# Scores issued one batch per slot, another order of work where the last group begins, and context loads on a second DMA queue

## The diff under test

Each slot computes the scores of one unit, u+3. In slot -1 VectorE takes the low part of unit 1's probabilities after the softmax of unit 2. In slot 56 VectorE adds the projection to `y` and takes the row statistics ahead of the softmax of unit 59, and GpSimd takes the power ahead of the low part of unit 58's probabilities. In slot 57 TensorE projects and turns the normalised rows before it attends, and ScalarE copies them earlier. The first four context tiles are issued from ScalarE; SyncE begins with the value weights.

```diff
+ACT_LOADS = 4
@@ scored_in(u)
-            return [v for v in (u + 3, u + 4) if unit(v)] if u % 2 else []
+            return [u + 3] if unit(u + 3) else []
@@ projects_first(u)
-            return u <= LAST and len(slot_products(u)) < 2
+            return u <= LAST + 1 and len(slot_products(u)) < 2
@@ SyncE
-            load_ctx(0)
             for c in range(C):
                 load_v(0, c)
-            for b in range(1, B):
+            for b in range(ACT_LOADS, B):
                 load_ctx(b)
@@ GpSimd, slots
+                if u == LAST:
+                    power(0, 1, 5)
                 if unit(u + 2) and u >= LAST:
                     pt_low(u + 2)
-                if LAST <= u < UNITS:
+                if LAST < u < UNITS:
                     power(u - LAST, 1, 4 + u - LAST + 1)
@@ ScalarE, start
+            for b in range(ACT_LOADS):
+                nc.scalar.dma_start(ctx_raw[:, b, :, :], ctx_t[b, :, :, :]).then_inc(ctx_in[b], 16)
             split_ctx(0)
@@ ScalarE, slots
+                if u == LAST + 1:
+                    act.wait_ge(az_done, 2)
+                    copy(az[:, :, :], ...).then_inc(az_stored, 1)
+                    turn_x2(turn)
                 if unit(u + 1) and u != -1:
                     store_ot(u + 1)
...
-                if u == LAST + 1:
-                    act.wait_ge(az_done, 2)
-                    copy(az[:, :, :], ...).then_inc(az_stored, 1)
-                if turn is not None and u < UNITS:
+                if turn is not None and LAST + 1 < u < UNITS:
                     turn_x2(turn)
@@ VectorE, slots
+            def first_stats(u):
+                dve.wait_ge(y_added, u + 1)
+                row_stats(0, 0)
+                row_aggr(0, 1, B)
...
-                if u == -1:
-                    pt_low(1)
+                if u == LAST:
+                    add_y(u)
+                    first_stats(u)
+                    ot_low(u + 1)
                 if unit(u + 3):
                     normalise(u + 3)
                     turn_blocks(u + 3)
-                if unit(u) and projects_first(u):
+                if u == -1:
+                    pt_low(1)
+                if unit(u) and projects_first(u) and u != LAST:
                     add_y(u)
...
-                if unit(u + 1):
+                if unit(u + 1) and u != LAST:
                     ot_low(u + 1)
...
-                if LAST <= u < UNITS:
+                if LAST < u < UNITS:
                     dve.wait_ge(y_added, u + 1)
                     row_stats(u - LAST, u - LAST)
```

More of the change, by code:

```diff
@@ L917, in _ @@
                     values_high(VALUE_SLOTS[u])
+                if u == LAST + 1:
+                    act.wait_ge(az_done, 2)
+                    copy(az[:, :, :], qx_ps[:, 1, 0:C * (JR + E_ACT)].rearrange("p (c n) -> p c n", c=C)).then_inc(az_stored, 1)
+                    turn_x2(turn)
                 if unit(u + 1) and u != -1:
@@ L924, in _ @@
                     base_high_part(c)
-                if u == LAST + 1:
-                    act.wait_ge(az_done, 2)
-                    copy(az[:, :, :], qx_ps[:, 1, 0:C * (JR + E_ACT)].rearrange("p (c n) -> p c n", c=C)).then_inc(az_stored, 1)
-                if turn is not None and u < UNITS:
+                if turn is not None and LAST + 1 < u < UNITS:
                     turn_x2(turn)
@@ L1158, in b_low @@
                 minus(b_stack[rows, :], qy_ps[rows, 1, :], b_stack[rows, :].bitcast(F32)).then_inc(bsel_stored, 1)
+            def first_stats(u):
+                dve.wait_ge(y_added, u + 1)
+                row_stats(0, 0)
+                row_aggr(0, 1, B)
             for u in ALL_SLOTS:
                 turn, mix = ffn_batches(u)
-                late = u % B == 0
                 if unit(u + 1) and pt_early(u + 1):
```

## The computation

```python
q = (query @ Wq + bq).reshape(B, L, NKV, G, HDIM)
k_, v_ = jnp.split(kv @ Wkv + bkv, 2, axis=-1)
scores = jnp.einsum('blkgd,bmkd->bkglm', q, k) * scale
attn = jax.nn.softmax(scores, axis=-1)
o = jnp.einsum('bkglm,bmkd->blkgd', attn, v).reshape(B, L, NHEAD * HDIM)
return o @ Wo + bo
...
x = x + _L0_xattn_ref(_layernorm(x), ctx_4096, ...)   # x, ctx: (8, 128, 512)
x = x + _L0_ffn_ref(_layernorm(x), ...)               # x @ W_base.T + gated low-rank terms
```

## Where the time went without the edit

| what | value |
|---|---|
| median of 3 runs | 580.66 us (580.46 to 580.92) |
| the profiled execution's own time | 580.63 us |
| its span | 578.5 us |
| PE busy | 567.7 us (98%) |
| DVE / ACT / POOL busy | 373.0 / 328.4 / 285.2 us |
| granted TensorE clock, mean | 0.999 |

### One profiled run, no edit

How to read it: one execution, slowest core, us unless ns; L and a number is a source line. 1 busy time by engine, 2 the same in 40 slices (tenths; PEclk the granted TensorE clock), 3 DMA queues, 4 the chain that set the end, 5 groups by cost and what they waited for, 6 DMA issues and landing times.

```text
span 578.5 us, 8936 instructions
## 1 busy us (share of the span) xinstructions
PE 567.7 (98%) x2782; PEld 472.9 (82%) x2782; DVE 373.0 (64%) x655; ACT 328.4 (57%) x981; POOL 285.2 (49%) x296
## 2 busy tenths in 40 slices
PE   8999999999999999999999999999999999989997
PEld 7888888878887888888888888888888888868885
DVE  3973221366786777667776876686677667877654
ACT  6245476466647655566656466656655566644421
POOL 2467697554766474446424552645274313533331
PEclk9999999999999999999999999999999999999999
DMA  8977745446544553454445445544643546232301
GB/s 288 349 222 208 261 133 213 107 149 183 151 112 127 179 143 92 144 148 147 127 130 167 117 115 150 157 113 118 188 141 83 147 112 200 74 74 56 110 36 56
DMA packets 78258, 84.28 MB, mean 146 GB/s; under 512 B 8434, under 2 KB 51442, under 8 KB 77956
## 3 DMA queue, kind: packets, MB, share of 16 engines
q1 hardware_dynamic: 78212, 83.72, 49.1%
HBM read 54.33 MB, written 29.36 MB: 145 GB/s over the span
## 4 chain that ended last, share of the span: by engine, by line
PE 69%; DVE 5%; ACT 2%; POOL 1%; issue 1%; ACTq 0%; DVEq 0%
PE out_ps L1302 27%; PE score_ps L1276 8%; PE qx_ps L1212 4%; PE qx_ps L1213 4%; PE qx_ps L1214 4%; PE qy_ps L1214 3%; PE qy_ps L1212 3%; PE qy_ps L1213 3%; PE att_ps L1212 2%; PE att_ps L1214 2%; PE att_ps L1213 2%; PE qy_ps L1375 2%; ACT prob L806 1%; PE qy_ps L1382 1%; POOL wo_lo L564 1%
## 5 line engine op out<-in xcount | busy, mean ns | idle before, releaser
L806 ACT ACTIVATE prob<-score_ps,neg_max 128x128 f32<-128x128 f32 x256 | 90.7, 366 | 139.6 <-DVE neg_max L1046 139.6
L564 POOL TENSOR_TENSOR wq_lo<-sum_q,wq_hi 128x256 fp32r<-128x256 f32 x64 | 51.1, 806 | 113.4 <-ACT wq_hi L709 113.4
L1302 PE MATMUL out_ps<-wo_hi,ot_hi 128*128 128x512 f32 x224 | 87.9, 392 | 0.2 <-DVE ot_lo L1072 0.2
L1302 PE MATMUL out_ps<-wo_hi,ot_lo 128*128 128x512 f32 x224 | 87.6, 391 | 0.0
L1302 PE MATMUL out_ps<-wo_lo,ot_hi 128*128 128x512 f32 x224 | 87.2, 389 | 0.0
L564 POOL TENSOR_TENSOR wq_lo<-raw_q,wq_hi 128x256 fp32r<-128x256 f32 x48 | 42.0, 886 | 34.9 <-ACT wq_hi L709 34.9
L982 DVE TENSOR_TENSOR pt_lo<-pt_raw,pt_hi 128x512 fp32r<-128x512 f32 x58 | 54.2, 934 | 6.5 <-ACT pt_hi L709 6.1
L1072 DVE SCALAR_TENSOR_TENSOR ot_lo<-att_ps,bias_v,ot_hi 128x512 fp32r<-128x512 f32 x64 | 46.9, 734 | 11.7 <-ACT ot_hi L819 10.4
L819 ACT ACTIVATE ot_hi<-att_ps,bias_v 128x512 fp32r<-128x512 f32 x64 | 44.9, 702 | 16.1 <-PE att_ps L1214 16.0
L1081 DVE TENSOR_TENSOR y<-out_ps,y 128x512 f32<-128x512 f32 x64 | 43.3, 676 | 16.4 <-PE out_ps L1302 16.4
L806 ACT ACTIVATION_READ_ACCUMULATOR prob<-score_ps,neg_max 128x1 f32 x256 | 51.9, 203 | 0.0
(11 more groups left out here) (202 smaller groups left out, 1349.8 us busy)
## 6 DMA issues: line engine op xcount, KB each, us to landing
pt_kept<-turned SPq DMA_DIRECT2D x256, 64.0 KB, 1.8
pt_raw<-pt_kept SPq DMA_DIRECT2D x64, 256.0 KB, 2.7
raw_q<-in_wq SPq DMA_DIRECT2D x32, 256.0 KB, 3.4
raw_o<-in_wo SPq DMA_DIRECT2D x32, 256.0 KB, 3.3
v_kept<-vst SPq DMA_DIRECT2D x16, 256.0 KB, 4.5
k_kept<-kst SPq DMA_DIRECT2D x12, 256.0 KB, 3.5
ctx_raw<-in_ctx_t SPq DMA_DIRECT2D x8, 256.0 KB, 5.5
raw_v<-in_wv SPq DMA_DIRECT2D x8, 256.0 KB, 5.4
```

The source lines that it names most:

```text
L564: return nc.gpsimd.tensor_tensor(dst, a, b, ALU.subtract)
L806: last = nc.scalar.activation(prob[:, h, :], score_ps[:, par, h * P:(h + 1) * P], ACT.Exp, bias=neg_max[:, par, h:h + 1], accum_out=exp_su ...
L1302: ins = nc.tensor.matmul(out_ps[:, :], s[:, par, cols], m, start=(h == 0 and i == 0), stop=(h == H - 1 and i == 2))
```

## Measured

About level: a run takes 0.46% less time than it did.

| | before | after |
|---|---|---|
| median of 5 runs | 580.66 us (580.46 to 581.16) | 578.01 us (577.17 to 579.80) |
| ratio after to before | | 0.9954, 95% interval 0.9935 to 0.9973 |
| the profiled execution's own time | 580.63 us | 579.80 us |
| its span | 578.5 us | 577.7 us |

The change makes the kernel 2.65 us faster (580.66 - 578.01). The profiled execution of after is the slowest of its five; how much of its loss at the start the other four share, no trace shows, so the start is read apart from the rest.

The account below looks back on a forecast made before the run. The prediction took TensorE, busy 98% of the span, to bound the kernel. It summed 580.7 - 3.2 (waits) + 2.8 (exits) + 0.2 (loads) = 580.6 us, said 580.4 for a little of the tail's wait, range 579.0 to 582.0.

Parts of the forecast that it names:

- most likely no difference: Whole kernel: chances given were faster 0.30, within 0.2% 0.46, slower 0.24.
- TensorE bounds the kernel and only its waits can be won: TensorE, whole kernel: busy 98% of the span at nearly full clock; only standstill can be gained, added work is paid in full.
- each of 32 extra exits from a score block costs 0.09 us: After score blocks: the next split matmul needs 0.32 us, not 0.23; 32 more exits with single blocks add 2.8 us.
- the waits are worth 3.2 us: TensorE's waits in slots 0, 56, 57 and 58: 3.5 us in all, of which 3.2 us should be filled.
- Which part fills the waits: Slots 56 to 58: unit 59's scores, statistics before the softmax and a 2.8 us projection before turned rows fill nearly all.
- this wait for `pt_lo` in slot 57: Slot 57: TensorE waits 0.4 us for `pt_lo`, counted among the 3.5 us of waits taken away.
- the loads cost 0.2 us, within 1 us: Start, job 0: value weights issued one transfer earlier, but three more context tiles share DMA engines; 0.2 us loss, within 1 either way.
- its unfavourable case: Whole kernel: exits paid, waits move to other slots by half, value weights land 1 us later; 582.5 us.

## Review

### Why the prediction was wrong

The main cause of the gain is that the scores are issued one unit per slot ("single scores"): with this alone the kernel takes 576.64 us instead of 580.55. The other order of work alone gives 1.8 us, both together 4.8 us (575.74 us), and the context loads on ScalarE's queue give 2.3 us of that back. The forecast was 580.4 us with a range of 579.0 to 582.0, most likely no difference; the measured 578.01 us lies below it.

Two moments in TensorE's list mark off the stretch behind the start: the first matmul of the third value job, and the first matmul of the last projection.

- **That TensorE bounds the kernel and only its waits can be won: right, but the 98% of busy time hides part of the waits.** With single scores, the new order and the old loads, the stretch between the two moments shrank by 5.54 us: 3.35 us of it had been shown as idle, and 2.19 us as busy (544.96 us before, 542.77 after).
- **That each of 32 extra exits from a score block costs 0.09 us, 2.8 us in all: wrong, and this is the step that failed.** The forecast saw that the split matmul after a pair of scores holds its place for 0.32 us instead of 0.23 and charged this to leaving the block. It did not ask what the block itself costs. A single block takes 0.81 us to the start of the next matmul, a pair 1.70 us: two singles (1.62 us) are 0.08 us shorter than the pair, which pays for the second exit. With the exit it is 0.89 us for one unit and 1.79 us for two. With single scores alone the kernel got 3.9 us faster, which leaves no room for a charge of 2.8 us that the waits would have had to pay first.
- **That the waits are worth 3.2 us: too small.** Between the two moments 5.5 us were won. The list of waits counts idle time from the modelled end of the last matmul, and that end lies 0.39 us after its start where the next may start after 0.23. In slot 0 before, ahead of an attention that waits for `ot_lo` (the low part of an attention output, made by VectorE), the timeline has

```profile
120.96 0.39 PE L1214 MATMUL qy_ps<-xn_hi,wq_lo 128*128 128x512 f32 x1
122.40 0.47 PE L1212 MATMUL att_ps<-pt_hi,v_hi_even 128*128 128x512 f32 x1 [1.06 <-DVE ot_lo L1072]
```

  So a wait listed with 1.06 us was a hole of 1.44 us from start to start, that is 1.21 us lost, and a loss below 0.16 us isn't listed at all: the first matmul of an attention at the beginning of five groups (at 231.38, 285.39, 339.38, 393.36 and 447.35 us before) held its place for 0.33 to 0.34 us instead of 0.23. Single scores fill these too.
- **Which part fills the waits: half right.** The forecast put the gain on the order and the cost on the scores. The order alone removed most of the waits of slots 0 and 57. The waits in slots 8 and 56 stayed with it (0.4 and 0.5 us). With a block of scores at the head of every slot the first is gone and the second is 0.2 us. In slot 8 the block lets VectorE finish `pt_lo`, the low part of the probabilities, 0.75 us ahead of its use. The forecast had placed this wait for `pt_lo` in slot 57; the trace before has it in slot 8, at 177.00 us. Single scores alone also brought the wait in slot 0 from 1.1 down to 0.2 us, so the two gains overlap: 3.9 and 1.8 us alone, 4.8 together.
- **That the loads cost 0.2 us, within 1 us: right direction, wrong size.** They cost 2.3 us here, and 2.4 us when put alone into the kernel before. The forecast named the sharing of the DMA engines but gave it too little: the value weights landed 6.0 us after their issue instead of 4.1. With only one context tile on ScalarE's queue they landed after 4.4 us and the loss was gone (0.9909 of the time before, against 0.9911 with none). The Trainium skill says in "DMA: Bandwidth & Descriptors", section "Queues, rings and completion order", that each DMA engine takes turns between the queues that have work for it. The trace agrees: context tiles that no engine needed yet landed at 5.45, 7.35 and 8.58 us, in between the value tiles that TensorE waited for (6.42, 8.66 and 9.35 us).
- **What the forecast did not have: the clock.** While TensorE waited for value tiles in the profiled run, its granted clock fell to 0.50 and stayed there until 15 us, with matmuls 0.43 us apart instead of 0.23, and the third value job began 4.0 us late. With ten filler matmuls between the tiles and four more ahead of them the clock stayed at 1.00, and that job began 2.0 us late. Each is one profiled execution. Among the five runs of the change the fastest has the highest mean clock (577.17 us at 0.999) and the slowest the lowest (579.80 at 0.994). With the loads alone, ten runs show this only for the slowest (585.18 us at 0.993); below it stand 582.82 us at 1.000 and 582.92 at 0.995. What the clock costs in the median is not settled.

In medians, the scores and the order won 4.8 us where the forecast had 0.4 (3.2 - 2.8), and the loads took 2.3 us where it had 0.2. These misses point in opposite ways, so the total of 580.4 us came nearer to 578.01 than its terms did, by luck. Its sum as written gives 580.5 and not 580.6, and its unfavourable case (exits paid, half of the waits moved, loads 1 us) about 582.9 and not 582.5; neither changes this account.

One difference stays unexplained in part. In the profiled run of the change the stretch behind the start shrank by 4.8 us, with the old loads by 5.5 us. About 0.5 us of this is a wait in slot 57 for the copied rows (`q_first`), behind a VectorE operation that took 1.31 us there and 0.76 us with the old loads. With the filler matmuls, and the loads still on ScalarE's queue, the same wait is 0.7 us; with one tile or none on that queue it is not listed. So part of what the loads cost may fall there; why the two engines met differently was not tried.

### What to carry to other kernels

Before charging a boundary between two kinds of matmul, add up start to start over the whole block and its first successors, once for a short block and once for a long one. Where the busiest engine waits in slots that hold no filler work, spread that work evenly over the slots before reordering anything else: here this alone gave 3.9 us, the reordering alone 1.8. Loads moved to a second queue competed with the first here: with three tiles among them that were not needed yet they lost 2.3 us, and the one tile that was needed at once neither lost nor gained (0.9909 against 0.9911). Look also at what a wait at the start does to TensorE's clock.

### What the runs showed of the hardware

- Four float32 score matmuls of 128 columns (eight passes in the record) cost 0.89 us including what the next matmul took beyond its usual 0.23 us, eight cost 1.79 us: splitting the block costs nothing.
- The granted clock shown for the first microseconds can't be trusted there: with the ScalarE loads alone the spacing of matmuls was still 0.43 us at 10.16 to 10.59 us under 1.00 in the clock's row, and before, where the row says 1.00 from 6 to 8 us, the timeline has

```profile
6.68 0.63 PE L1213 MATMUL score_ps<-wv_lo,ctx_hi 128*128 128x512 f32 x1
7.11 0.63 PE L1214 MATMUL score_ps<-wv_hi,ctx_lo 128*128 128x512 f32 x1
```

  The spacing tells the level. The Trainium skill gives 426.7 and 215.7 ns between starts of 512-column matmuls at the two levels ("TensorE: Matmul & The Clock Gate", section "Wait — 56ns, not 53.3ns?"). The traces agree at the lower level (0.42 to 0.43 us) and show 0.22 to 0.24 us at the higher.
- A VectorE normalisation of 128x512 took 1.31 us where a GpSimd subtraction overlapped it by 1.0 us, 0.76 us where the overlap was 0.5 us, and 0.51 us where there was none.
